# A selective scan: B's diagonal blocks loaded from a DRAM image in place of being built by three engines

## The chip, the cores and the metric

The kernel runs on one core of a Trainium2 chip, alone. Its inputs lie in DRAM at the start and its output has to lie there at the end. The metric is the device time of one execution in microseconds (us), median of several runs. A core has five engines that run their own instruction streams side by side: PE (matrix multiply, TensorE), DVE (VectorE), ACT (ScalarE), POOL (GpSimd) and SP (SyncE, which here only issues transfers). They are ordered among each other by semaphores alone. Transfers issued by an engine are carried out by 16 DMA engines.

## The reference, cut to what matters

The function is a sandwich of three blocks on x of shape (16, 256, 128): half a mixture of experts, a Mamba block, half a mixture of experts. The change lies in the Mamba block:

```python
proj = x @ W_in                                   # 128 -> 2 * 256
raw, gate = split(proj, 2)
h = silu(causal_conv4(raw) + conv_b)
ts, Bmat, C = split(h @ W_x, [64, 80])            # 64, 16 and 16 columns
dt = softplus(ts @ W_dt + b_dt)
dA = exp(dt[..., None] * A)                       # per channel and state n = 0..15
dBu = dt[..., None] * Bmat[:, :, None, :] * h[..., None]
state = dA * state + dBu                          # over the 256 steps of a sequence
y = sum_n(state * C) + h * D
return (y * silu(gate)) @ W_out
```

## The kernel before, in words

The 4096 tokens are taken in eight chunks (`NQ`) of 512 tokens, two sequences each, numbered q from 0. A chunk has 16 steps (`STEPS`), numbered n. A step holds 32 channels by 16 states: 128 partitions are 4 slots of 32 channels, each slot with 4 states taken two at a time, so one step's scan is 128 by 1024.

What one step does, and where it stands in the code:

- PE, `dbu` (L909 to L930): 64 small matmuls (L925) write dBu of a step into one of two pairs of PSUM banks. Their moving operand is a row of `dB`, B's diagonal blocks: for each of 16 states n and 8 groups of 64 tokens a 64 by 64 matrix with B[n, token] on its diagonal and zero elsewhere. A `dbu` waits until the scan of two steps before has read its banks, and is placed two steps ahead of its scan.
- ACT, `decays` (L1161, exponentials at L1173): dA of a step, four steps ahead of the scan. They read `dtR`, dt repeated over slots, which comes through DRAM (`dt_dram`).
- DVE, `scan` (L1298, instruction at L1303): state = dA * state + dBu.
- POOL, `times_c` (L1377, L1385): the product of the state with C, out of `Cf`, which comes through DRAM too (`c_dram`).
- PE, `sum_states` (L945, L949): sums the products over the states with a folding matrix.

Around these steps a chunk's front work (two chunks ahead, called f in the code) and back work (one chunk ahead, called b) is placed by hand at fixed values of n. On PE: `dtu_transposes` at n = 1 and 3, `raw` at 4 and 5, `out_proj` at 6 and 7, `x_proj` at 10, `dt_proj` at 12 and 14, `b_transposes` (L876, L883) at 13, `gates` (L858, L860) at 15. On DVE: `dt` (L1285, L1288) at n = 15 and at n = 0 of the next chunk, `y_out` (L1291, L1295) at 2 and 11, `tap` (L1274, L1282) at 6 to 8. `y_out(q - 1, 1)` at n = 2 needs the last `sum_states` of the chunk before, which PE holds at n = 0 and n = 1, each behind that step's `dbu`. `gates(b, 1)` at n = 15 waits for the second `dt`.

How B's diagonals are made, for one chunk: `x_parts` (L1114, L1120) copies B and C of a chunk from PSUM to the tile `bc` (a slice of R1). PE transposes B's 16 rows (L883), ACT copies the result to `BT` (`bt_copy`, L1135, L1140), and then four blocks k of 128 by 1024 are made as the identity's fold times a broadcast column: k = 0 and 1 by DVE (`diagonal`, L1265, L1270) at n = 0 and 1 of the chunk before (n = 3 and 4 in chunk 0), k = 2 by POOL (L1397, L1400) at n = 9, k = 3 by ACT in 16 pieces of 128 by 64 (L1153, L1157) at n = 0, 1, 7 and 10. `dB` has two buffers, so a block may be written once the `dbu` of two chunks before are done.

SP issues, for each chunk in this order (`mamba_sync`, L796): four loads of `Cf` (L813), four loads of `dtR` for the first half of the channels (`load_rows(b, 0)`, L801, after half of the decays before have read the buffer), four for the second half, two stores of C for the chunk after (L823, after `bc` is written), two stores of dt (L828, after `dt`). Ahead of the scan, the first mixture of experts ends with its last weight loads (`moe_sync`, L344), a wait for the scattered rows and the loads of `YK` (L398).

Of the kernel before, what the change touches and what calls it, by code (L numbers as in the profile page):

```python
# [21 lines left out]
FP = mybir.dt.float32  # L22
# [7 lines left out]
P = 128  # L30
# [70 lines left out]
def macaron(nc, x_in, W_in, conv_w, conv_b, W_x, W_dt, b_dt, A_log, D_w, W_out,  # L101
            gate_w, gate_b, w1, b1, w2, b2, out):
    ctx = ExitStack()
    with ctx:
# [9 lines left out]
        b2_dram = nc.dram_tensor("b2_dram", [3, E, D], BF).ap()  # L114

# [228 lines left out]
        def moe_sync(e, S, f):  # L344
# [46 lines left out]

            e.wait_ge(*S.at("y_psum", PAIRS))
# [403 lines left out]
        def mamba_sync(e):  # L796
# [6 lines left out]

            for b in range(-1, NQ):
                if b >= 0:
                    if b == 0:
                        load_rows(b, 0)
                    wait(e, "c_stored", 32 * (b + 1))
                    wait(e, "prod", STEPS * (b - 1))
                    if b == 0:  # L810
                        e.wait_ge(*F[0].at("sum", 8))
                    for slot in range(SLOTS):
                        e.dma_start(Cf[b % 2][CW * slot:CW * slot + CW].rearrange("p g b t -> p (g b t)"),  # L813
                                    c_dram[b].rearrange("(s g) t -> s (g t)", s=SLOTS)[slot].unsqueeze(0)
                                    .broadcast_to([CW, GS * CH])).then_inc(M("c_loaded"), 16)
                    if b > 0:
                        load_rows(b, 0)
                    load_rows(b, 1)
                f = b + 1
                if f < NQ:  # L820
                    wait(e, "bc", f + 1)
                    for bb in range(2):
                        e.dma_start(c_dram[f].rearrange("n (b k s) -> n b k s", k=4, b=2)[:, bb],  # L823
                                    bc[NS:2 * NS, :].rearrange("n (k b s) -> n b k s", k=4, b=2)[:, bb])\
                            .then_inc(M("c_stored"), 16)
                    for h in range(C2):
                        wait(e, "dt", 2 * f + h + 1)
                        e.dma_start(dt_dram[f, h], DT[:, h, :]).then_inc(M(f"dt_stored{h}"), 16)  # L828
# [10 lines left out]
        def mamba_tensor(e):  # L839
# [36 lines left out]
            def b_transposes(b):  # L876
                wait(e, "bc", b + 1)
                wait(e, "y", 2 * b - 3)
                wait(e, "BT", b)
                if b == 1:  # L880
                    wait(e, "tap", 12)
                for k in range(4):
                    last = nc.tensor.transpose(ps[:, 4, NS * k:NS * k + NS], block_of(bc[0:NS, :], k),  # L883
                                               ident[DTR:DTR + NS, DTR:DTR + NS])
                last.then_inc(M("bt_psum"), 1)
# [23 lines left out]
            def dbu(st):  # L909
# [6 lines left out]
                if n == 0:  # L916
                    wait(e, "diag", 2 * q + 2)
                    wait(e, "diag_pool", q + 2)
                    wait(e, "diag_act", q)
# [12 lines left out]
            def skip(q, h):  # L932
                if h == 0:
                    wait(e, "BT", min(NQ, q + 2))
                    if q >= 1:
                        wait(e, "diag", 2 * min(NQ, q + 2))
# [69 lines left out]
            b_transposes(1)  # L1006
            dbu(0)
            dbu(1)
            for q in range(NQ + 1):
                b, f = q + 1, q + 2  # L1010
                run, prev, back, front = 0 <= q < NQ, q >= 1, 0 <= b < NQ, f < NQ
                for n in range(STEPS):
# [48 lines left out]
                    if n == 13:  # L1061
                        if run:
                            sum_states(q, 1, 0, 1)
                        if front:
                            b_transposes(f)
# [6 lines left out]
        def mamba_scalar(e):  # L1072
# [41 lines left out]
            def x_parts(b):  # L1114
# [3 lines left out]
                wait(e, "bt_psum", b)  # L1118
                wait(e, "c_stored", 32 * b)
                nc.scalar.activation(bc.rearrange("n (k b s) -> n b k s", k=4, b=2),  # L1120
# [14 lines left out]
            def bt_copy(b):  # L1135
                wait(e, "bt_psum", b + 1)
                wait(e, "diag", 2 * b)
                wait(e, "diag_pool", b and b + 1)
                wait(e, "diag_act", b - 1)
# [12 lines left out]

            def diagonal(b, n0, n1):  # L1153
                wait(e, "BT", b + 1)
                wait(e, "dbu", STEPS * (b - 1))
                for n in range(n0, n1):
                    last = nc.scalar.activation(dB[b % 2][:, 3, n, :], fold64[:, :], ACT.Copy, scale=BT[:, 3, n:n + 1])  # L1157
                if n1 == NS:
                    last.then_inc(M("diag_act"), 1)
# [45 lines left out]
            bt_copy(1)  # L1205
# [3 lines left out]
            for q in range(NQ):  # L1209
                b, f = q + 1, q + 2  # L1210
                run, back, front = 0 <= q < NQ, 0 <= b < NQ, f < NQ
                for n in range(STEPS):
# [5 lines left out]
                    if n in (0, 1, 7, 10) and back:  # L1218
                        n0 = 4 * (0, 1, 7, 10).index(n)
                        diagonal(b, n0, n0 + 4)  # L1220
# [20 lines left out]
                    if n == 13 and front:  # L1241
                        bt_copy(f)
# [9 lines left out]
        def mamba_vector(e):  # L1252
# [12 lines left out]
            def diagonal(b, k):  # L1265
                wait(e, "bt_psum", b + 1)
                wait(e, "BT", b + 1)
                column = BT[:, k, :] if b < 2 else ps[:, 4, NS * k:NS * k + NS]
                wait(e, "dbu", STEPS * (b - 1))
# [76 lines left out]
            for q in range(NQ + 1):  # L1346
                b, f = q + 1, q + 2
                run, prev, back, front = 0 <= q < NQ, q >= 1, 0 <= b < NQ, f < NQ
                for n in range(STEPS):
# [7 lines left out]
                    if n - (3 if q == 0 else 0) in (0, 1) and back:  # L1357
                        diagonal(b, n - (3 if q == 0 else 0))
# [17 lines left out]
        def mamba_pool(e):  # L1376
# [20 lines left out]
            def diagonal(b, k):  # L1397
                wait(e, "BT", b + 1)
                wait(e, "dbu", STEPS * (b - 1))
# [4 lines left out]
            for q in range(-2, NQ):  # L1404
                for n in range(STEPS):
                    if n < C2 and q + 1 >= 0 and q + 1 < NQ and q != 0:
                        dtu(q + 1, n)
                    if n == 9 and q + 1 >= 0 and q + 1 < NQ:
                        if q == -1:
                            e.wait_ge(*F[0].at("sum", 8))  # L1410
                            diagonal(0, 3)
                        diagonal(q + 1, 2)
# [178 lines left out]
```

## Time and profile before

| | us |
|---|---|
| median of 3 runs | 773.03 |
| the three runs | 772.39, 773.03, 779.96 |
| span of the profiled execution | 785.4 |
| busy in that span: PE, DVE, POOL, ACT | 661.6, 591.7, 477.3, 446.5 |

The profile is of one execution whose own time is 785.4 us from first to last instruction; what lies around its span is not listed apart. It is 12.4 us above the median of the runs shown. The scan stage runs from 227 to 580 us of it; before it and behind it lie the two mixtures of experts. A row of the timeline has the start, the length, the engine, the line of the code, the operation, the tiles and shapes and the count; brackets at its end hold the idle time before it and what ended that.

### The profile page before, as it was taken

To read this page: it belongs to the slowest core of one execution; us is meant where nothing else is said; L and a number is where in the kernel's file an instruction comes from.
4 is the path that set the end of the run, shared out by engine and by line. 5 is a ranking of instruction groups with operands and counts; after the bars stand their busy time and mean duration, and the time that the engine had idled before them with its cause. 6 is when DMAs were issued, how large, how long until landed. Compare 5 with 4: busy or idle time off the path is not lost.

```text
span 785.4 us, 27833 instructions
## 1 busy us (share of the span) xinstructions
PE 661.6 (84%) x11802; PEld 394.6 (50%) x11802; DVE 591.7 (75%) x1006; ACT 446.5 (57%) x927; POOL 477.3 (61%) x308
## 2 busy tenths in 40 slices
PE   6538999999977989899999989898987169999857
PEld 2524655566654545454544545454546045555547
DVE  7993444443699999999999999999999944435425
ACT  2401554452789889889897989877614004444420
POOL 3004665540148998989899998999950035555520
PEclk8858999999999899999999999999998579999979
DMA  8997999727283250525225250522019978997438
GB/s 272 399 332 216 342 324 303 230 84 275 93 207 81 59 137 21 134 45 137 58 72 123 58 136 13 132 57 58 4 30 393 357 208 311 315 327 248 152 129 315
DMA packets 87061, 141.07 MB, mean 180 GB/s; under 512 B 9443, under 2 KB 34669, under 8 KB 85664
## 3 DMA queue, kind: packets, MB, share of 16 engines
q1 hardware_dynamic: 82528, 126.99, 52.6%
q0 software_dynamic: 4416, 12.39, 4.3%
q8 instruction: 90, 1.47, 0.8%
q14 instruction: 27, 0.22, 0.1%
HBM read 112.02 MB, written 27.57 MB: 178 GB/s over the span
## 4 chain that ended last, share of the span: by engine, by line
PE 58%; DVE 21%; ACT 6%; issue 5%; DMA 4%; another core or an unknown queue 3%; SPq 1%; POOL 0%; DVEq 0%; ACTq 0%; POOLq 0%
PE ps L925 13%; DVE BIG L1303 9%; PE ps L574 7%; PE ps L547 7%; PE ps L949 5%; PE ps L557 4%; PE ps L601 3%; DMA BIG<-y_dram 2%; PE ps L869 2%; PE ps L971 2%; PE ps L894 2%; PE ps L942 2%; ACT BIG L1173 2%; PE ps L537 2%
## 5 line engine op out<-in xcount | busy, mean ns | idle before, releaser
L1385 POOL TENSOR_TENSOR BIG<-BIG,R 128x1024 f32<-128x1024 f32 x127 | 299.7, 2388 | 26.1 <-DVE BIG L1303 25.9
L1303 DVE TENSOR_TENSOR_SCAN BIG<-BIG,ps 128x1024 f32<-128x1024 f32 x128 | 285.7, 2271 | 5.9 <-PE ps L925 4.8
L925 PE MATMUL ps<-BIG,stack 64*32 64x128 f32 x8192 | 151.7, 277 | 30.7 <-DVE BIG L1303 26.8
L925 PEld LDWEIGHTS ps<-BIG,stack 64*32 64x32 f32 x8192 | 116.1, 107 | 109.2 <-DVE BIG L1303 76.7
L771 POOL DMA_INDIRECT R<-xn_dram,tok_idx x64 | 65.1, 1018 | 90.7 <-DVE row_idx L704 70.9
L782 POOL DMA_INDIRECT y_dram<-BIG,row_idx x64 | 64.6, 1010 | 80.6 <-DVE BIG L728 34.9
L1173 ACT ACTIVATE BIG<-R,An 128x510 f32<-128x510 f32 x128 | 84.3, 710 | 5.9 <-DVE BIG L1303 5.8
L1173 ACT ACTIVATE BIG<-BIG,An 128x510 f32<-128x510 f32 x128 | 83.8, 709 | 0.2
L728 DVE COPY BIG<-ps 128x128 f32<-128x128 f32 x64 | 18.4, 288 | 86.1 <-remote 53.0
L413 ACT ACTIVATE BIG<-ps 128x128 f32<-128x128 f32 x64 | 16.9, 265 | 112.0 <-PE ps L537 75.1
L419 ACT ACTIVATE BIG<-BIG 128x512 f32<-128x512 f32 x64 | 40.2, 628 | 70.8 <-DVE BIG L720 62.0
L574 PE MATMUL ps<-BIG 128*64 128x128 f32 x960 | 70.1, 280 | 4.5 <-issue 4.5
L949 PE MATMUL ps<-BIG,fold 128*32 128x512 f32 x512 | 69.1, 613 | 0.2 <-POOL BIG L1385 0.2
L713 DVE COPY BIG<-ps 128x512 f32<-128x512 f32 x64 | 44.0, 687 | 30.4 <-PE ps L547 19.6
L547 PE MATMUL ps<-BIG 128*64 128x512 f32 x240 | 64.6, 617 | 0.6 <-ACT BIG L413 0.6
L557 PEld LDWEIGHTS ps<-ident,BIG 128*128 128x128 f32 x256 | 35.7, 209 | 50.7 <-issue 38.5
L574 PEld LDWEIGHTS ps<-BIG 128*64 128x64 f32 x960 | 52.9, 136 | 10.8 <-issue 6.6
L720 DVE TENSOR_TENSOR BIG<-ps,b1T 128x512 f32<-128x512 f32 x64 | 44.0, 687 | 11.1 <-remote 4.3
L557 PE MATMUL ps<-ident,BIG 128*128 128x128 f32 x256 | 47.8, 309 | 0.0
L1392 POOL TENSOR_TENSOR state_more<-state_more,BIG 128x512 f32<-128x512 f32 x16 | 20.3, 1273 | 32.8 <-DVE state_more L1288 32.8
L428 ACT ACTIVATE BIG<-ident,gate 128x128 f32<-128x128 f32 (+1 forms) x112 | 38.0, 386 | 0.0
L1282 DVE SCALAR_TENSOR_TENSOR BIG<-ps,vcol,BIG 128x506 f32<-128x506 f32 (+2 forms) x48 | 34.8, 738 | 4.0 <-ACT BIG L1093 2.7
(185 smaller groups left out, 957.2 us busy)
## 6 DMA issues: line engine op xcount, KB each, us to landing
BIG<-in_L_ffn_w SPq DMA_DIRECT2D x120, 512.0 KB
y_dram<-zeros SPq DMA_DIRECT2D x6, 2048.0 KB
BIG<-y_dram SPq DMA_DIRECT2D x18, 512.0 KB, 8.9
BIG<-dt_dram SPq DMA_DIRECT2D x32, 256.0 KB, 4.8
R<-c_dram SPq DMA_DIRECT2D x32, 256.0 KB, 4.6
R<-dt_dram SPq DMA_DIRECT2D x32, 256.0 KB, 4.8
xn_dram<-R POOLq DMA_DIRECT2D x2, 2048.0 KB, 11.0
dt_dram<-state_more SPq DMA_DIRECT2D x16, 256.0 KB, 2.1
```

Of the source, the lines that this page charges most:

```text
L547: last = nc.tensor.matmul(ps[a * CAP:(a + 1) * CAP, 1 + s % 2, :], xt[s % 2][:, a * CAP:(a + 1) * CAP], w1s[b][:, a, :], start=True, stop= ...
L557: last = nc.tensor.transpose(ps[:, 3 + s % 2, c * P:(c + 1) * P], hs[s % 2].rearrange("n (p c) -> n c p", c=HC)[:, c, :], ident[:, :])
L574: last = nc.tensor.matmul(ps[a * CAP:(a + 1) * CAP, 5 + s % 2, 0:D], hT[s % 2][:, c, a * CAP:(a + 1) * CAP], w2s[b][:, a, c, :], start=Fal ...
L713: nc.vector.tensor_copy(hs[s % 2], ps[:, 1 + s % 2, :]).then_inc(S("hs"), 1)
L720: nc.vector.tensor_tensor(hb[s % 2].rearrange("p (c n) -> p c n", n=CAP), ps[:, 3 + s % 2, :].rearrange("p (c n) -> p c n", n=CAP), bias, ...
L771: nc.gpsimd.indirect_dma_start(xg[s], None, xn_dram[f], bass.IndirectOffsetOnAxis(tok_idx[:, j:j + 1].bitcast(U32), 0), bounds_check=T - 1 ...
L782: nc.gpsimd.indirect_dma_start(y_dram[f], bass.IndirectOffsetOnAxis(row_idx[:, j:j + 1].bitcast(U32), 0), yo[s], None, bounds_check=K * T ...
L925: last = nc.tensor.matmul(ps[CW * slot:CW * slot + CW, 2 * (st % 2) + b, :] .rearrange("p (g k s) -> p k g s", g=2, k=4)[:, k], dT[q % 2][ ...
L949: last = nc.tensor.matmul(ps[CW * j:CW * j + CW, 4 + h, :], fold32[:, :], prod[(st + j) % RP][:, :, g, :], start=False, stop=(gp == 1 and ...
L1173: last = nc.scalar.activation(dA[:, st % 6, :, g, 1:SEQ], dtR[h][:, j, :].rearrange("p (b t) -> p b t", b=2)[:, :, 1:SEQ], ACT.Exp, scale= ...
L1303: nc.vector.tensor_tensor_scan(state[st % 3], dA[:, st % 6].rearrange("p b g t -> p (b g t)"), ps[:, u:u + 2, :].rearrange("p b n -> p (b ...
L1385: nc.gpsimd.tensor_tensor(prod[st % RP], state[st % 3].rearrange("p (b g t) -> p b g t", b=2, g=2), Cf[q % 2][:, 2 * gp:2 * gp + 2].rearra ...
```

## The change

From chunk 1 on no engine builds B's diagonals. A DRAM tensor `b_dram` of 128 rows of 4096 numbers is filled with zeros once, near the end of the first mixture of experts. For each chunk f from 1 on, SP stores B from `bc` onto the diagonals of that image, in eight transfers of 16 by 64 single numbers, each number to an address of its own. For each chunk b from 1 on, SP loads the image into `dB` in four transfers of 512 KB (one for each k), which wait until 0, 6, 8 and 10 of the preceding chunk's `dbu` are done. The zeros off the diagonals are never overwritten. Chunk 0's diagonals are built as before. Waits on `BT` and the diagonals go from PE and ACT; `dbu` of a chunk's first step waits for the loads, and `x_parts` waits until the diagonal stores of the chunk before it, which read `bc`, have landed.

```diff
+        b_dram = nc.dram_tensor("b_dram", [P * 4096 + 64], FP).ap()
+        b_rows = b_dram[0:P * 4096].rearrange("(p x) -> p x", x=4096)
+        b_diagonal = [b_dram[64 * 4096 * b:64 * 4096 * b + 64 * 4097].rearrange("(s x) -> s x", x=4097)[:, 0:4096]
+                      .rearrange("s (k n t) -> k n s t", k=4, n=NS)[:, :, :, 0] for b in range(2)]
...
+            if f == 0:
+                e.dma_start(b_rows.rearrange("p (r c) -> p r c", c=128),
+                            zeros[:, :].unsqueeze(1).broadcast_to([P, 32, 128])).then_inc(M("b_zeroed"), 16)
             e.wait_ge(*S.at("y_psum", PAIRS))
...
+            def store_diagonals(f):
+                wait(e, "b_zeroed", 16)
+                wait(e, "b_loaded", 64 * (f - 1))
+                for bb in range(2):
+                    for k in range(4):
+                        e.dma_start(b_diagonal[bb][k], bc[0:NS, :].rearrange("n (k b s) -> n b k s", k=4, b=2)[:, bb, k],
+                                    allow_slow_non_contiguous=True).then_inc(M("b_stored"), 16)
+
+            def load_diagonals(b, k):
+                if k == 0:
+                    wait(e, "b_stored", 16 * 8 * b)
+                wait(e, "dbu", STEPS * (b - 1) + (0, 6, 8, 10)[k])
+                e.dma_start(dB[b % 2][:, k].rearrange("p n s -> p (n s)"), b_rows[:, 1024 * k:1024 * k + 1024])\
+                    .then_inc(M("b_loaded"), 16)
...
                     if b > 0:
+                        load_diagonals(b, 0)
                         load_rows(b, 0)
+                        for k in range(1, 4):
+                            load_diagonals(b, k)
                     load_rows(b, 1)
...
+                    if f > 0:
+                        store_diagonals(f)
                     for h in range(C2):
...
-                    wait(e, "diag", 2 * q + 2)
-                    wait(e, "diag_pool", q + 2)
-                    wait(e, "diag_act", q)
+                    wait(e, "diag", 2)
+                    wait(e, "diag_pool", 2)
+                    wait(e, "b_loaded", 64 * q)
...
-                        if front:
-                            b_transposes(f)
...
+                wait(e, "b_stored", 16 * 8 * (b - 1))
...
-                    if n in (0, 1, 7, 10) and back:
-                        n0 = 4 * (0, 1, 7, 10).index(n)
-                        diagonal(b, n0, n0 + 4)
...
-                    if n == 13 and front:
-                        bt_copy(f)
...
-                    if n - (3 if q == 0 else 0) in (0, 1) and back:
-                        diagonal(b, n - (3 if q == 0 else 0))
...
-                        diagonal(q + 1, 2)
```

On DVE, where chunk 1 goes over to chunk 2, before (L1303 is a scan, L1288 `dt`, L1270 `diagonal`, L1295 `y_out`):

```order
L1288 SCALAR_TENSOR_TENSOR state_more<-ps,state_more 128x512
L1303 SCALAR_TENSOR_TENSOR BIG<-BIG,ps 128x1024
L1288 SCALAR_TENSOR_TENSOR state_more<-ps,state_more 128x512
L1270 TENSOR_TENSOR BIG<-fold,ps 128x1024
L1303 SCALAR_TENSOR_TENSOR BIG<-BIG,ps 128x1024
L1270 TENSOR_TENSOR BIG<-fold,ps 128x1024
L1303 SCALAR_TENSOR_TENSOR BIG<-BIG,ps 128x1024
L1295 TENSOR_TENSOR BIG<-ps,BIG 128x512
```

And DVE at the same place after the change (L1305 is the scan, L1290 `dt`, L1297 `y_out`):

```order
L1290 SCALAR_TENSOR_TENSOR state_more<-ps,state_more 128x512
L1305 SCALAR_TENSOR_TENSOR BIG<-BIG,ps 128x1024
L1290 SCALAR_TENSOR_TENSOR state_more<-ps,state_more 128x512
L1305 SCALAR_TENSOR_TENSOR BIG<-BIG,ps 128x1024 x2
L1297 TENSOR_TENSOR BIG<-ps,BIG 128x512
```

The two diagonals between the second `dt` and `y_out` are gone, and two scans stand there back to back.

On SP, between the stores of a chunk and the second half of its `dtR`, before (L823 stores C, L828 stores dt, L813 loads `Cf`, L801 loads `dtR`; names behind "waits" are semaphores):

```order
L823 DMA c_dram<-R 16x4x64 [waits m_bc]
L823 DMA c_dram<-R 16x4x64
L828 DMA dt_dram<-state_more 128x512 [waits m_dt] x2
L813 DMA R<-c_dram 32x2048 [waits m_prod,m_c_stored]
L813 DMA R<-c_dram 32x2048 x3
L801 DMA BIG<-dt_dram 32x4x512 [waits m_dA,m_dt_stored0]
L801 DMA BIG<-dt_dram 32x4x512 x3
L801 DMA R<-dt_dram 32x4x512 [waits m_dA,m_dt_stored1]
```

And SP there after the change (L851 stores C, L819 stores the diagonals, L858 stores dt, L838 loads `Cf`, L826 loads the diagonals, L811 loads `dtR`):

```order
L851 DMA c_dram<-R 16x4x64
L819 DMA b_dram<-R 16x64x1 [waits m_b_loaded,m_b_zeroed]
L819 DMA b_dram<-R 16x64x1 x7
L858 DMA dt_dram<-state_more 128x512 [waits m_dt] x2
L838 DMA R<-c_dram 32x2048 [waits m_prod,m_c_stored]
L838 DMA R<-c_dram 32x2048 x3
L826 DMA BIG<-b_dram 128x1024 [waits m_dbu,m_b_stored]
L811 DMA BIG<-dt_dram 32x4x512 [waits m_dA,m_dt_stored0]
L811 DMA BIG<-dt_dram 32x4x512 x3
L826 DMA BIG<-b_dram 128x1024 [waits m_dbu] x3
L811 DMA R<-dt_dram 32x4x512 [waits m_dA,m_dt_stored1]
```

Eight stores of single numbers (16 by 64, the last size 1) stand ahead of the stores of dt, and the first load of the image, with its wait for those stores, stands ahead of the loads of `dtR`.

## Rows read from the trace of the kernel before

**Rows 1.** The page: shares by engine in the chain that ended last.

```profile
PE 58%; DVE 21%; ACT 6%; issue 5%; DMA 4%; another core or an unknown queue 3%; SPq 1%; POOL 0%; DVEq 0%; ACTq 0%; POOLq 0%
```

**Rows 2.** Busy time in one period: length; PE, PEld, DVE, ACT, POOL; clock, DMA share, GB/s.

```profile
306.90:351.60 44.70, 41.06 (x1143) 22.30 (x1143) 43.94 (x29) 39.26 (x74) 41.78 (x20) 1.00 0.37 87
```

**Rows 3.** Who waited for whom, 227 to 580: total us, times, longest.

```profile
PEld ps L925 <- DVE BIG L1303: 76.7, 70, 2.6
...
PE ps L925 <- DVE BIG L1303: 26.8, 27, 2.3
...
DVE BIG L1303 <- PE ps L925: 4.8, 10, 0.9
```

**Rows 4.** Timeline of DVE where chunk 1 goes over to chunk 2.

```profile
321.80 0.69 DVE L1288 SCALAR_TENSOR_TENSOR state_more<-ps,state_more 128x512 f32<-128x512 f32 x1 [0.31 <-ACT state_more L1133]
322.40 1.21 DVE L1270 TENSOR_TENSOR BIG<-fold,ps 128x1024 f32<-128x1024 f32 x1
323.53 2.28 DVE L1303 TENSOR_TENSOR_SCAN BIG<-BIG,ps 128x1024 f32<-128x1024 f32 x1
325.73 1.20 DVE L1270 TENSOR_TENSOR BIG<-fold,ps 128x1024 f32<-128x1024 f32 x1
326.84 2.28 DVE L1303 TENSOR_TENSOR_SCAN BIG<-BIG,ps 128x1024 f32<-128x1024 f32 x1
329.04 0.67 DVE L1295 TENSOR_TENSOR BIG<-ps,BIG 128x512 f32<-128x512 f32 x1
```

**Rows 5.** Timeline of PE over the same stretch.

```profile
317.24 0.42 PE L883 MATMUL ps<-ident,R 16*128 16x16 f32 x4
317.59 1.16 PE L925 MATMUL ps<-BIG,stack 64*32 64x128 f32 x64
...
322.54 1.13 PE L860 MATMUL ps<-R,Wg 128*128 128x512 f32 x2 [0.60 <-DVE state_more L1288]
323.60 1.16 PE L925 MATMUL ps<-BIG,stack 64*32 64x128 f32 x64
324.68 1.06 PE L949 MATMUL ps<-BIG,fold 128*32 128x512 f32 x8
325.87 1.16 PE L925 MATMUL ps<-BIG,stack 64*32 64x128 f32 x64
326.95 1.06 PE L949 MATMUL ps<-BIG,fold 128*32 128x512 f32 x8
```

**Rows 6.** Timeline of DVE in chunk 0: its first diagonal.

```profile
237.56 3.01 DVE L1270 TENSOR_TENSOR BIG<-fold,BT 128x1024 f32<-128x1024 f32 x1
240.49 2.27 DVE L1303 TENSOR_TENSOR_SCAN BIG<-BIG,ps 128x1024 f32<-128x1024 f32 x1
```

**Rows 7.** Timelines of ACT (`bc` written) and of SP in one period.

```profile
312.22 0.59 ACT L1120 ACTIVATE R<-ps 32x512 f32<-32x512 f32 x1
312.84 1.33 ACT L1173 ACTIVATE BIG<-BIG,An 128x510 f32<-128x510 f32 x2
...
314.75 0.90 SPq L823 DMA_DIRECT2D c_dram<-R  x2
...
331.65 1.74 SPq L801 DMA_DIRECT2D BIG<-dt_dram  x4
...
357.53 1.33 ACT L1173 ACTIVATE BIG<-BIG,An 128x510 f32<-128x510 f32 x2
```

**Rows 8.** Transfers: the SP queue's packets; the stretch that fills `y_dram` (columns as Rows 2).

```profile
q1 hardware_dynamic: 82528, 126.99, 52.6%
...
BIG<-dt_dram SPq DMA_DIRECT2D x32, 256.0 KB, 4.8
...
47.00:66.00 19.00, 8.77 (x106) 7.21 (x107) 13.86 (x24) 0.00 (x0) 0.48 (x1) 0.59 1.06 307
```

**Rows 9.** Timeline of SP at the end of the first mixture of experts.

```profile
156.45 0.41 SPq L352 DMA_DIRECT2D BIG<-in_L_ffn_w  x1
180.74 8.39 SPq L398 DMA_DIRECT2D BIG<-y_dram  x15
```

More of the change, by code:

```diff
@@ L877, in b_transposes @@
                 wait(e, "bc", b + 1)
[L878 to L881, printed above, removed]
                 for k in range(4):
@@ L933, in skip @@
                 if h == 0:
-                    wait(e, "BT", min(NQ, q + 2))
-                    if q >= 1:
-                        wait(e, "diag", 2 * min(NQ, q + 2))
+                    wait(e, "BT", 1)
                     wait(e, "y", 2 * q - 1)
@@ L1005, in mamba_tensor @@
             dt_proj(1, 1)
-            b_transposes(1)
             dbu(0)
@@ L1060, in mamba_tensor @@
                             dt_proj(f, 0)
-                    if n == 13:
-                        if run:
-                            sum_states(q, 1, 0, 1)
-                        if front:
-                            b_transposes(f)
+                    if n == 13 and run:
+                        sum_states(q, 1, 0, 1)
                     if n == 14 and front:
@@ L1117, in x_parts @@
                 nc.scalar.activation(ts[0:DTR, :], ps[0:DTR, x_bank(b), :], ACT.Copy)
-                wait(e, "bt_psum", b)
+                wait(e, "bt_psum", min(1, b))
                 wait(e, "c_stored", 32 * b)
+                wait(e, "b_stored", 16 * 8 * (b - 1))
                 nc.scalar.activation(bc.rearrange("n (k b s) -> n b k s", k=4, b=2),
@@ L1136, in bt_copy @@
                 wait(e, "bt_psum", b + 1)
-                wait(e, "diag", 2 * b)
-                wait(e, "diag_pool", b and b + 1)
-                wait(e, "diag_act", b - 1)
                 nc.scalar.activation(BT[:, :, :], ps[:, 4, 0:4 * NS].rearrange("p (k n) -> p k n", k=4), ACT.Copy)\
@@ L1151, in x_copy @@
                     .then_inc(M("x"), 1)
[L1153 to L1159, printed above, removed]
             def decays(st):
@@ L1204, in mamba_scalar @@
             softplus_rest(1, 1)
-            bt_copy(1)
             decays(2)
@@ L1265, in diagonal @@
             def diagonal(b, k):
-                wait(e, "bt_psum", b + 1)
                 wait(e, "BT", b + 1)
-                column = BT[:, k, :] if b < 2 else ps[:, 4, NS * k:NS * k + NS]
-                wait(e, "dbu", STEPS * (b - 1))
+                column = BT[:, k, :]
                 nc.vector.tensor_tensor(dB[b % 2][:, k], fold64[:, :].unsqueeze(1).broadcast_to([P, NS, 64]),
@@ L1398, in diagonal @@
                 wait(e, "BT", b + 1)
-                wait(e, "dbu", STEPS * (b - 1))
                 nc.gpsimd.tensor_tensor(dB[b % 2][:, k], fold64[:, :].unsqueeze(1).broadcast_to([P, NS, 64]),
@@ L1407, in mamba_pool @@
                         dtu(q + 1, n)
[L1408 to L1411, printed above, removed]
-                        diagonal(q + 1, 2)
+                    if n == 9 and q == -1:
+                        e.wait_ge(*F[0].at("sum", 8))
+                        diagonal(0, 3)
+                        diagonal(0, 2)
                     if 0 <= STEPS * q + n < STEPS * NQ - 1:
```

## The prediction, made before the changed kernel ran

> **What bounds the kernel now.** I read the chain that ended last first. PE holds 58% of it and DVE 21% [rows 1], so on that view alone taking work from DVE would buy little. The chain is an average over three stages, though, and this change touches one, the scan, which repeats every 44.7 us (ACT's first exponential of a new chunk's decays starts at 312.84, and one chunk later at 357.53 [rows 7]). So I read one period by busy time next: DVE 43.94 of 44.70 us, POOL 41.78, PE 41.06, ACT 39.26, DMA share 0.37 [rows 2]. DVE is full, and the next two engines are only 2 to 3 us behind it. The table of waits settles which of PE and DVE waits for the other: PE waited for DVE's scans 76.7 us (at weight loads) and 26.8 us (at matmuls) over the stage, DVE for PE's dBu only 4.8 us [rows 3]. The chain names PE so often because PE releases the next scan, not because it is the longer one. The scan stage is DVE's, with PE close behind, and PE's order inside a chunk must be walked through.
>
> **What the change removes, and what of it counts.** For chunks 1 to 7, so seven times: two DVE diagonals, one of POOL, 16 small ones of ACT, four PE transposes and ACT's copy of them.
>
> DVE. Where a chunk goes over to the next, the diagonals take 1.13 us (322.40 to 323.53) and 1.11 us (325.73 to 326.84) [rows 4]. Just ahead of them the second `dt` stood idle 0.31 us for ACT's softplus [rows 4]; that waits for PE's `dt_proj`, which the four transposes hold up by 0.35 us (317.24 to 317.59) [rows 5]. With them gone I take this idle to vanish. DVE alone could therefore start `y_out` at 329.04 - 0.31 - 1.13 - 1.11 = 326.49.
>
> PE is late next. `y_out` of the old chunk needs the last `sum_states`, and PE reaches it only after a fixed run that begins when the second `dt` ends: `gates`, `dbu`, sum, `dbu`, sum. Today `dt` ends at 322.40 and `gates` starts 0.14 later [rows 4, 5]. Moved up by 0.31, `gates` starts at 322.23. Then 1.06 (`gates`, 322.54 to 323.60), 1.08 (`dbu`, 323.60 to 324.68), 1.06 (the sum's own length), 1.08 (325.87 to 326.95) and 1.06 again [rows 5] end at 327.57, and with the same 0.14 of signalling `y_out` starts at 327.71. Both `dbu` find their banks free: the scan that the second one waits for would end at 324.3. So a boundary gains 329.04 - 327.71 = 1.33 us of DVE's 2.55, and `y_out` shows a new wait of about 1.2 us for PE's sum. Behind it the chunk runs in its old order with everything moved up alike. There are six such boundaries (chunk 1 to chunk 6 as the running one): 8.0 us. The ends for one are 0.35 us (if only PE's transposes count) and 2.55.
>
> Chunk 0 has its two diagonals at n = 3 and 4, and the first takes 2.93 us there (237.56 to 240.49) [rows 6]. With 1.11 for the second, DVE gives up 4.04; the ends are nothing and 4.04. As at the other boundaries I take about half: 2.0.
>
> POOL's diagonal and ACT's work come off engines with room, 2.9 and 5.4 us of a period [rows 2]; I count them at nothing. If POOL is late anywhere, losing this helps it.
>
> **What it adds.** (a) The zero fill of 2 MB. The fill of `y_dram` is the same transfer three times over and ran at 307 GB/s [rows 8], so this takes 2.1 MB / 307 = 6.8 us. SP issues it after 156.45 + 0.41 and has nothing to do until 180.74 [rows 9]: hidden by 17 us; without that cover it would cost 6.8.
>
> (b) The loads: four of 512 KB for a chunk, 2.1 MB, 6.8 us of the DMA engines at that rate. The last is released by `dbu` 10, placed at n = 7, and needed at n = 14, seven steps of about 2.7 us later. A landing of dt took 4.8 us [rows 8]. Nothing.
>
> (c) The stores: 8 x 16 x 64 = 8192 pieces of 4 bytes for a chunk, 512 for each of 16 DMA engines. No such transfer is in this trace. Lower end: nothing on the path. For the price of a piece the nearest row is the `y_dram` fill, whose pieces are 512 bytes into DRAM too: 307 GB/s over 512 bytes and 16 engines is 26.7 ns for a piece [rows 8]. The upper one is the mean of all packets of SP's queue, 0.526 x 16 x 785.4 us / 82528 = 80 ns at 1.5 KB each [rows 8]. So 512 pieces take 13.7 to 41 us. I take 13.7, as the row with the kindest size and the same direction. What hides them: `bc` is written at 312.22, SP finishes the stores of C at 314.75 + 0.90 = 315.65 [rows 7] and can start. Behind the stores stand on SP the stores of dt, `Cf`, and, by the new wait, the first image load and the loads of `dtR`. `dtR` is due when ACT starts the next chunk's decays, 312.84 + 44.7 = 357.5; with 1.74 us to issue [rows 7] and 4.8 to land [rows 8] it must be issued by 351. That leaves 35 us, or 68 ns for a piece. By occupancy it is tighter: a period of 43.4 us less today's 0.37 x 44.7 = 16.5 [rows 2] less 6.8 for the loads leaves 20 us, 39 ns for a piece. At 26.7 ns the stores fit both.
>
> The Trainium skill's page "DMA: Bandwidth & Descriptors" (Rules for kernel authors) speaks against such a store: a last dimension with a stride becomes one descriptor for each element, and it should be rearranged to be contiguous. Its section on bandwidth gives a floor of about 10.5 ns for a packet; an estimate from that figure, 512 x 10.5, is 5.4 us, which would be hidden as 13.7 is.
>
> **The sum.** 8.0 + 2.0 = 10.0 us less. Against the profiled execution, 785.4 - 10.0 = 775.4; that one ran 12.4 us above the median of the runs shown, and since the sum is a difference I set it against the median: 773.0 - 10.0 = 763.0 us.
>
> **The rivals.**
>
> Slower: the stores do not drain in time. Place: SP's queue between the stores of C and the first image load; from 39 ns a piece on by occupancy (68 at the latest), SP waits for `b_stored`, the loads of `dtR` behind it come late, ACT's decays and then the scans wait. Half way between the two rows, at 53 ns, stores (27.3) plus other traffic (16.5 + 6.8) make a period of 50.6 us instead of 44.7, six times over: +35, so 808 us. At 80 ns it would be 64.3 a period and about 890. For it: no row shows 4 byte pieces, and SP's transfers are in one queue. Against it: the row of like direction is at half the price. The Trainium skill's same page (Specifications) has small transfers, under 512 bytes, do a read-modify-write, and this is the rule behind this rival; no row here shows a piece that small carrying data.
>
> No change: PE is as full as DVE, so the diagonals' time turns wholly into waits for PE. Then only the 0.35 us of transposes counts, 6 x 0.35 = 2.1: 771 us. For it: 41.06 of 44.70 busy and 58% of the chain [rows 1, 2]. Against it: 103 us of waits of PE for DVE [rows 3].
>
> More: the sums do not hold `y_out` up, and all of DVE's time is won: 6 x 2.55 + 4.04 = 19.3, so 754 us. Against it: the walk on PE above, which rests on rows of the very place.
>
> **How the numbers follow.** The forecast gets 0.60, the late stores 0.15, PE full 0.15, all of DVE's time 0.10. A measurement of this kernel can tell about 1%, 7.7 us, from no change. Faster by more: forecast and the last rival, 0.70; within: 0.15; slower: 0.15. The range leaves out the late stores and the far half of the last rival, so about 0.2: 756 to 772 us.
>
> **What would show it.** Right: a period of 43.2 to 43.5 us; no L1270 rows after chunk 0; DVE's `y_out` at n = 2 waiting about 1.2 us for PE's sum; `dt` no longer waiting for ACT; SP's first image load issued before or with the old time of the `dtR` loads, about 17 us after the stores of C; no wait of PE for a load of the image. Wrong: SP waiting long for stores into `b_dram`, ACT's exponentials waiting for `dt_dram` loads, a DMA share near 0.9 through the scan, or a period of 44.4 or more with PE never idle. If the period is near 42.2, the walk on PE was wrong. The zero fill would show as a later first load of `YK` than 24 us after the last weight load.

## The result, and the profile after

The change made the kernel slower: 801.4 us median (795.4 to 811.0, 4 runs) against 775.9 for the kernel before in the same call, a ratio of 1.033 with a 95% interval of 1.028 to 1.038. One of the four, 811.0, was an execution in a slower state, and the middle of the other three is 798.8. The forecast was 763, range 756 to 772. The profiled execution of after took 795.4 us with a span of 793.7.

The page first: the chain by engine (beside [rows 1]) and two DMA queues (beside [rows 8]).

```profile
q1 hardware_dynamic: 148912, 144.00, 64.8%
...
q8 instruction: 90, 1.47, 0.8%
...
PE 66%; DVE 15%; issue 8%; DMA 4%; POOL 3%; ACT 3%; SPq 1%; POOLq 0%; DVEq 0%; ACTq 0%
```

DVE lost 6 points of the chain, PE and "issue" gained 11: the chain now runs through PE, and through time in which no wait is named. One period of after (columns as [rows 2]):

```profile
315.70:361.60 45.90, 42.05 (x1140) 22.71 (x1140) 42.14 (x26) 35.07 (x56) 39.23 (x19) 1.00 0.61 131
```

DVE, POOL and ACT each lost the work that was to go (DVE 43.94 to 42.14), yet the period is 1.2 us longer than [rows 2]'s, and this is the shortest of the five whole ones, which average 48.1 us. No engine is full, and the DMA share of 0.61 is not full either. The table of waits over the scan (as [rows 3]), and behind it two rows of the same table of the kernel before, where PE's `dbu` is L925:

```profile
PEld ps L951 <- issue: 75.7, 85, 3.9
...
PEld ps L951 <- DVE BIG L1305: 49.2, 49, 2.2
...
PE ps L951 <- issue: 25.0, 18, 3.6
...
DVE BIG L1305 <- PE ps L951: 20.1, 17, 5.6
...
PE ps L951 <- DVE BIG L1305: 13.4, 17, 1.9
...
DVE BIG L1297 <- PE ps L973: 9.3, 7, 3.1
...
PE ps L931 <- issue: 4.4, 1, 4.4
...
DVE BIG L1305 <- ACT BIG L1183: 3.3, 3, 1.5
```

```profile
PEld ps L925 <- issue: 29.9, 40, 1.2
...
PE ps L925 <- issue: 2.4, 4, 0.9
```

Against [rows 3] the roles have turned: PE's waits for DVE fell from 76.7 and 26.8 to 49.2 and 13.4, DVE's for PE's dBu (line 951 here) rose from 4.8 to 20.1. And PE's matmuls stood 25.0 us for nothing that the profile names, where the kernel before has 2.4. ACT, which the rival of late stores would have starved, held the scans up for 3.3 us only. DVE at the boundary (beside [rows 4]):

```profile
318.67 0.69 DVE L1290 SCALAR_TENSOR_TENSOR state_more<-ps,state_more 128x512 f32<-128x512 f32 x1 [0.65 <-ACT state_more L1154]
319.28 2.28 DVE L1305 TENSOR_TENSOR_SCAN BIG<-BIG,ps 128x1024 f32<-128x1024 f32 x1
322.50 2.29 DVE L1305 TENSOR_TENSOR_SCAN BIG<-BIG,ps 128x1024 f32<-128x1024 f32 x1 [0.94 <-issue]
325.55 0.69 DVE L1297 TENSOR_TENSOR BIG<-ps,BIG 128x512 f32<-128x512 f32 x1 [0.77 <-PE ps L973]
```

The diagonals are gone, and `y_out` starts 6.9 us after `dt` (325.55 - 318.67) instead of 7.2 [rows 4]. PE a little later (beside [rows 5]):

```profile
328.49 0.84 PE L951 MATMUL ps<-BIG,stack 64*32 64x128 f32 x35 [0.75 <-DVE BIG L1305]
330.03 0.66 PE L951 MATMUL ps<-BIG,stack 64*32 64x128 f32 x29 [0.69 <-issue]
...
335.20 0.62 PE L951 MATMUL ps<-BIG,stack 64*32 64x128 f32 x18
336.70 0.91 PE L951 MATMUL ps<-BIG,stack 64*32 64x128 f32 x46 [0.87 <-issue]
...
381.00 0.65 PE L951 MATMUL ps<-BIG,stack 64*32 64x128 f32 x28
384.17 1.01 PE L951 MATMUL ps<-BIG,stack 64*32 64x128 f32 x36 [2.52 <-issue]
385.11 1.93 PE L973 MATMUL ps<-BIG,fold 128*32 128x512 f32 x8
```

This is the row to learn from. A `dbu` is 64 matmuls alike, with every wait at its head; in [rows 5] each runs through as x64. Here they break off after 35, 18 and 28, where no semaphore is asked for, and stand for 0.7 to 2.5 us. What is missing in the middle of such a group is not data.

The last row shows a second loss. Eight matmuls of a sum take 1.93 us there for 1.06 in [rows 5], because the granted clock had fallen to 0.50, the lower of its two levels (1.2 GHz in place of 2.4). Three of the five stretches at that clock in after's scan (columns as [rows 2]) begin in or just behind PE's three longest stops, of 2.52, 4.41 and 3.61 us:

```profile
384.72:388.13 3.41, 3.41 (x24) 0.73 (x12) 2.86 (x2) 0.00 (x0) 0.49 (x1) 0.50 0.47 143
473.46:480.29 6.83, 3.50 (x38) 2.03 (x46) 2.06 (x1) 1.81 (x3) 4.76 (x3) 0.50 1.06 244
531.49:538.32 6.83, 5.62 (x75) 2.66 (x76) 3.58 (x2) 1.33 (x2) 2.71 (x2) 0.50 0.27 79
```

SP, and then the landings (beside [rows 7, 8]):

```profile
307.53 0.90 SPq L851 DMA_DIRECT2D c_dram<-R  x2
308.53 9.93 SPq L819 DMA_DIRECT2D b_dram<-R  x8
...
324.15 0.35 SPq L826 DMA_DIRECT2D BIG<-b_dram  x1
328.00 2.03 SPq L811 DMA_DIRECT2D BIG<-dt_dram  x4
330.76 13.38 SPq L826 DMA_DIRECT2D BIG<-b_dram  x3
```

```profile
BIG<-b_dram SPq DMA_DIRECT2D x28, 512.0 KB, 6.3
...
BIG<-dt_dram SPq DMA_DIRECT2D x32, 256.0 KB, 6.1
```

The eight stores were issued in 9.93 us, and nothing behind them was late enough to keep ACT, and a scan behind it, waiting for more than the 3.3 us above. The fill of the image, where the first mixture of experts ends (beside [rows 9]):

```profile
148.46 0.41 SPq L359 DMA_DIRECT2D BIG<-in_L_ffn_w  x1
148.92 0.58 SPq L400 DMA_DIRECT2D b_dram<-zeros  x1
172.97 8.21 SPq L408 DMA_DIRECT2D BIG<-y_dram  x15
```

24.5 us from the last weight load to the first load of YK, 24.3 before.

### The profile page after: what moved, and what is told of

It is laid out like the page before. It is cut to its first block, busy times and chain, and to the rows that moved or that the text cites. A ratio compares the mean times of both kernels' runs of the same rounds, so it can differ in the third digit from the quotient of the medians.

```text
span 793.7 us, 27661 instructions
## 1 busy us (share of the span) xinstructions
PE 669.0 (84%) x11774; PEld 398.3 (50%) x11774; DVE 585.0 (74%) x992; ACT 419.7 (53%) x808; POOL 463.1 (58%) x301
## 3 DMA queue, kind: packets, MB, share of 16 engines
q8 instruction: 90, 1.47, 0.8%
## 4 chain that ended last, share of the span: by engine, by line
PE 66%; DVE 15%; issue 8%; DMA 4%; POOL 3%; ACT 3%; SPq 1%; POOLq 0%; DVEq 0%; ACTq 0%
PE ps L951 15%; PE ps L557 8%; PE ps L584 8%; PE ps L973 6%; PE ps L567 5%; DVE BIG L1305 5%; PE ps L611 3%; POOL BIG L1385 3%; DMA BIG<-y_dram 2%; PE ps L547 2%; PE ps L920 2%; PE ps L885 2%; PE ps L890 2%; PE ps L899 2%; PE ps L525 2%
## 5 line engine op out<-in xcount | busy, mean ns | idle before, releaser
L1305 DVE TENSOR_TENSOR_SCAN BIG<-BIG,ps 128x1024 f32<-128x1024 f32 x128 | 286.9, 2274 | 31.9 <-PE ps L951 21.6
L951 PE MATMUL ps<-BIG,stack 64*32 64x128 f32 x8192 | 161.6, 280 | 40.2 <-issue 25.7
L951 PEld LDWEIGHTS ps<-BIG,stack 64*32 64x32 f32 x8192 | 120.6, 107 | 130.2 <-issue 77.4
L1183 ACT ACTIVATE BIG<-BIG,An 128x510 f32<-128x510 f32 x128 | 82.0, 708 | 0.3
L973 PE MATMUL ps<-BIG,fold 128*32 128x512 f32 x512 | 70.7, 626 | 0.5 <-DVE BIG L1315 0.5
L584 PE MATMUL ps<-BIG 128*64 128x128 f32 x960 | 65.7, 279 | 0.0
L584 PEld LDWEIGHTS ps<-BIG 128*64 128x64 f32 x960 | 51.2, 136 | 4.0
L567 PE MATMUL ps<-ident,BIG 128*128 128x128 f32 x256 | 47.8, 309 | 0.0
```

The lines of the kernel that those rows point to most:

```text
L567: last = nc.tensor.transpose(ps[:, 3 + s % 2, c * P:(c + 1) * P], hs[s % 2].rearrange("n (p c) -> n c p", c=HC)[:, c, :], ident[:, :])
L584: last = nc.tensor.matmul(ps[a * CAP:(a + 1) * CAP, 5 + s % 2, 0:D], hT[s % 2][:, c, a * CAP:(a + 1) * CAP], w2s[b][:, a, c, :], start=Fal ...
L951: last = nc.tensor.matmul(ps[CW * slot:CW * slot + CW, 2 * (st % 2) + b, :] .rearrange("p (g k s) -> p k g s", g=2, k=4)[:, k], dT[q % 2][ ...
L973: last = nc.tensor.matmul(ps[CW * j:CW * j + CW, 4 + h, :], fold32[:, :], prod[(st + j) % RP][:, :, g, :], start=False, stop=(gp == 1 and ...
L1183: last = nc.scalar.activation(dA[:, st % 6, :, g, 1:SEQ], dtR[h][:, j, :].rearrange("p (b t) -> p b t", b=2)[:, :, 1:SEQ], ACT.Exp, scale= ...
L1305: nc.vector.tensor_tensor_scan(state[st % 3], dA[:, st % 6].rearrange("p b g t -> p (b g t)"), ps[:, u:u + 2, :].rearrange("p b n -> p (b ...
```

## The experiments

Three theories. **Starved PE**: PE runs out of instructions. They come in 16 KB packets on the queue called q8 (90 packets, 1.47 MB; 90 x 16384 bytes over PE's 23,548 matmuls and weight loads is 62.6 bytes each; within the scan there is one packet for every 254 of them, in before as in after), and the added transfers hold these packets up. **Late rows**: SP or the landings of dt's rows come late, and ACT and DVE with them. **Walk wrong**: the engines' relief was never there. Later **Bytes** joined: the cost goes by what is moved, wherever it is put.

All in one table. "Stage" runs from the first scan to the end of the last, in the profiled run, "chunks" are chunk 0, the mean of 1 to 5, chunk 6, chunk 7 (start of a chunk's first scan to the next one's); "PE idle" is the row of PE's `dbu` matmuls waiting for issue. Each row's stage, chunks and idle come from one trace.

| kernel | median us | ratio to before (95%) | stage | chunks | PE idle |
|---|---|---|---|---|---|
| before (profiled) | 773.0 | 1 | 350.6 | 46.9, 44.8, 41.5, 38.4 | 2.4 |
| after | 801.4 | 1.033 (1.028 to 1.038) | 372.9 | 47.8, 48.1, 47.3, 37.2 | 25.0 |
| neither | 769.3 | 0.995 (0.993 to 0.997) | 341.2 | 43.1, 44.1, 40.3, 37.2 | 5.1 |
| loads only | 780.1 | 1.008 (1.004 to 1.011) | 356.6 | 43.4, 46.2, 45.2, 37.2 | 12.2 |
| stores only | 790.2 | 1.023 (1.020 to 1.026) | 359.6 | 47.0, 46.7, 40.6, 38.6 | 12.9 |
| before + stores | 784.2 | 1.013 (1.009 to 1.017) | 364.5 | 47.1, 47.4, 42.4, 37.9 | 13.8 |
| stores as rows | 769.7 | 0.995 (0.993 to 0.998) | 347.9 | 46.4, 44.2, 41.6, 38.7 | 6.1 |
| stores spaced | 777.8 | 1.009 (1.005 to 1.013) | 349.3 | 48.7, 43.9, 44.1, 37.2 | 11.1 |
| neither, no fill | 765.6 | 0.990 (0.986 to 0.994) | 340.5 | 43.5, 44.2, 39.0, 37.2 | 3.0 |
| loads spaced | 768.0 | 0.994 (0.990 to 0.997) | 344.3 | 43.7, 44.2, 41.3, 38.5 | 5.7 |
| all spaced | 785.5 | 1.013 (1.007 to 1.019) | 365.4 | 47.2, 47.1, 45.5, 37.3 | 13.8 |
| DVE's two, spaced | 786.1 | 1.015 (1.010 to 1.020) | 360.7 | 44.0, 46.8, 44.5, 38.0 | 13.6 |
| every load spaced | 773.7 | 1.000 (0.998 to 1.002) | 349.1 | 48.0, 44.0, 44.0, 37.2 | 8.9 |

**Neither, loads only, stores only.** Three parts of the change.

```diff
 neither:     -store_diagonals(f)   -load_diagonals(b, k)   (and their waits)
 loads only:  -store_diagonals(f)   (loads wait for the fill alone)
 stores only: -load_diagonals(b, k) (stores wait for the stores before)
```

> The changed kernel without its diagonal stores and image loads; B's blocks of chunks 1 to 7 are left as they lie in SBUF, so dBu of these chunks is not the reference's. Three theories. Starved PE: the new transfers delay PE's instruction stream (in the changed kernel PE stood 25 us at matmuls and 76 us at weight loads with nothing but 'issue' as the cause, before 2.4 and 30), and the engines' relief alone is worth what was predicted: about 10 us below the kernel before, 763 to 769 us against 776, 'issue' idle of PE in the scan back under 5 us at matmuls, a period near 43.4. Late rows: the SP queue delivers dtR and Cf late behind the stores; it gives the same here. Walk wrong: PE's own order eats the whole gain whatever the transfers do: 775 or more.

> The image loads stay (of an image that remains zero, so B counts as zero from chunk 1 on), the diagonal stores are left out. Starved PE: the loads are half or more of the added bytes and most of the added engine time, so 'issue' idle remains at a good part: 775 to 790 us. Late rows: without stores nothing on SP is held up, so it falls to the run without either: 763 to 769.

> The diagonal stores stay, the image loads are left out (B's blocks stale from chunk 1 on). Starved PE: the pieces of 4 bytes drain in about 9 us a chunk, so a smaller part of the 'issue' idle remains, 768 to 785 us. Late rows: nothing waits for the stores except the next chunk's copy of B, so 763 to 769.

Waits of neither, and its DVE at the same boundary; then one row of loads only and one of stores only:

```profile
DVE BIG L1290 <- PE ps L967: 5.6, 7, 1.1
PE ps L945 <- issue: 5.1, 9, 1.2
...
DVE BIG L1298 <- PE ps L945: 2.5, 7, 0.9
```

```profile
319.57 0.69 DVE L1290 TENSOR_TENSOR BIG<-ps,BIG 128x512 f32<-128x512 f32 x1 [0.75 <-PE ps L967]
```

```profile
PE ps L949 <- issue: 12.2, 12, 3.1
```

```profile
PE ps L947 <- issue: 12.9, 17, 1.9
```

The relief is there: the stage is 9.4 us shorter (350.6 to 341.2; 7.9 against a second trace of before, below) and DVE waits 0.8 us a chunk for PE's sum. The loads cost 10.8 us (780.1 - 769.3) and the stores 20.9; 769.3 + 10.8 + 20.9 = 801.0, well within after's runs (795.4 to 811.0). So both terms that the prediction set at nothing carry the loss, and each adds some 7 to 8 us of PE's idle. Walk wrong falls.

**Before with the stores.** The eight stores and the fill added to the kernel before, whose engines keep building the diagonals.

```diff
+store_diagonals(f)   # behind the stores of C; nothing reads the image
```

> The kernel before, its engines building all diagonals, plus the zero fill and the diagonal stores, which nobody reads. Starved PE: the stores alone cost time, though PE has some 3 us of slack in a period to hide stalls in: 776 to 790, with PE's 'issue' idle up. Late rows: the stores end long before dtR's loads are due, so no change: 776 within 3.

10.0 us more (1.013), so about half of what the same stores cost where DVE's diagonals are gone. I read this as PE's stalls being taken up in part by the slack it has there; no run tried that reading, but PE's idle is as long there (13.8 and 12.9).

**Stores as rows, stores spaced, and neither without the fill.** In the first two there are still no loads. As rows, each store's 1024 numbers go out as 16 rows of 256 bytes instead of 1024 pieces of 4 bytes, and no longer to the diagonals. Spaced, the pieces stay and the eight stores wait for steps that lie apart.

```diff
 as rows:
-e.dma_start(b_diagonal[bb][k], bc...[:, bb, k])
+e.dma_start(b_rows[64*bb:64*bb+NS, 1024*k:1024*k+64], bc...[:, bb, k])
 spaced:
+wait(e, "dbu", STEPS*(f-2) + (14, 15, 17, 18, 20, 21, 23, 24)[i])
```

> The run with stores alone (790 us against 769 with neither), its eight transfers a chunk kept with their waits and their 32 KB, but each going to 16 rows of 256 bytes in the image in place of 1024 single numbers: 128 pieces a chunk for 8192. B's blocks stale from chunk 1 on. Starved PE by the pieces: the cost goes, 769 to 773. Cost of eight more transfers on SP, their waits or the wait of the copy of B: it stays at 785 to 793.

> The run with stores alone, the eight stores of single numbers no longer in one burst: each waits for one or two steps of dBu more than the last, so that they spread over about 11 of the 16 steps. B's blocks stale from chunk 1 on. If PE's instruction fetch suffers from the burst (a queue of pieces ahead of it): 772 to 780, 'issue' idle of PE at half. If each piece costs alike wherever it lies: 786 to 793.

> The run with neither stores nor loads, without the zero fill of the image too (B's blocks stale from chunk 1 on). It gained 5 us in its time though its scan stage was 9 us shorter than that of the kernel before in the traces. If the fill is the difference (its 2 MB collide with the end of the first mixture of experts): 763 to 766. If the fill is hidden as I took it: 768 to 771, as with it, and the missing 4 us lie elsewhere.

Same bytes, same transfers, same waits as rows, and the whole 20.9 us is gone (769.7): what costs is that B goes out as single numbers. Their number, their size and their scattered places changed together, so which of the three it is stays open. Spaced, 12.4 of the 20.9 us come back with all pieces kept, and three chunks run undisturbed. One of them:

```profile
315.40:358.65 43.25, 40.87 (x1139) 22.16 (x1138) 41.86 (x27) 35.31 (x57) 39.93 (x19) 1.00 0.49 90
```

This is the period of 43.2 to 43.5 that was forecast. What is left sits in chunk 0, into which fall all eight stores for chunk 1, the first three for chunk 2 and dt's rows, and in chunks 5 and 6. Neither without the fill is 3.7 us under neither; the intervals just overlap, and neither trace shows what the fill would delay, so its price stays open between 0 and 4 us.

**Before again**, a second trace of the kernel before.

> The kernel before, unchanged, for a second profile beside these runs: a scan stage of 350 us as in the first (all theories); first scan near 220 to 224 us instead of 227.6, since the first profile ran 12 us above the median.

Span 770.7, stage 349.1, chunk 0 45.9, PE's idle for issue from the first scan on 0.7 us: small in this trace too.

**When the fetch comes.** The records of q8 can be laid beside PE's stops (times in us, read from the packets of the traces; C's load is the 1 MB that fills `Cf` at a chunk's start):

```text
kernel              16 KB fetch moved   PE goes on   fetch before it started
after               327.17 to 328.52    330.03       320.2
after               333.94 to 335.28    336.70       327.2
after               381.60 to 382.94    384.17       373.3
loads only          517.71 to 518.74    520.20
stores spaced       237.28 to 238.57    240.10
DVE's two, spaced   326.60 to 327.81    329.26       317.2
```

Each time PE goes on 1.2 to 1.5 us after the packet has landed. That holds beyond these rows: of the 20 stops of PE of more than 0.5 us in after's scan, 17 end 1.2 to 1.7 us behind a packet, the other three 2.1 to 3.6. The fetch is late and not PE: between the fetches at 320.2 and 327.2 PE started 428 matmuls and weight loads, between 317.2 and 326.6 in DVE's two 460, and in the kernel before at the same place (321.3 to 329.0) 301, where 254 go to a packet. And the records of the data packets show what ran ahead of it: in the 3 us before the fetch began, the 16 DMA engines were full with loads at 15 of the 20 stops (a busy share of 0.91 to 1.06); at the other five, 4 byte pieces were draining at a share of 0.42 to 0.61.

What the stops cost can be added up. Stops inside the `dbu` groups (more than 0.2 us between the starts of two neighbouring matmuls) sum to 3.4 us in before, 7.9 in neither, 16.2 with the loads, 19.1 with the stores and 30.1 in after. The stage ran at half the clock for 10.2, 6.1, 18.0, 18.1 and 27.3 us. As an estimate, a stretch at half the clock loses half its length: against neither this gives 14.3 us for the loads, 17.2 for the stores and 32.8 for after, and their stages are 15.4, 18.4 and 31.7 us longer.

In the kernel before, at the five starts of a chunk from 279 to 458 us, the fetches on either side of C's load lie 7.2 to 7.7 us apart (the load takes 5 us, and the second fetch comes as it ends), and PE does not stop there. In DVE's two (below) these gaps are 8.3 to 9.4 us. The gap alone does not decide: in after's chunk 6 PE stood 3.6 us (to 532.70) where the fetches were 7.1 us apart.

**Loads spaced, all spaced, DVE's two.** Loads alone as eight halves, one for a step, behind dt's rows; the whole change so, with one store for a step; and the kernel before with only DVE's two diagonals taken from the image.

```diff
 loads spaced (gates of the halves):
-wait(e, "dbu", STEPS*(b-1) + (0, 6, 8, 10)[k])
+wait(e, "dbu", STEPS*(b-1) + (6, 7, 8, 9, 10, 11, 12, 13)[2*k+i])
 all spaced: stores at (14 to 21), halves at (7, 8, 9, 10, 11, 12, 12, 13)
 DVE's two:  four stores at (14, 16, 18, 20), four halves at (7, 9, 11, 12)
```

> Loads alone, without B's stores (so the image holds zeros off chunk 0 and the states of chunks 1 to 7 are not computed), as in the run of loads alone (780.1 us, +10.8 us on the run with neither), but each 512 KB transfer in two halves, one half for each of eight scan steps, and all of them behind dt's first rows instead of one ahead of them and three in a row behind. Same bytes, same 4 KB-a-row order halved to 2 KB pieces. Starved PE (a burst of transfers keeps PE's instruction fetch waiting, so it goes by the length of the burst): +2 to +6 us on the run with neither, 771 to 776, and PE's idle time with nothing but issue named in the scan stage down from 12.2 to 5 to 8 us. Bytes (the cost goes by what is moved, wherever it is put): 778 to 783, no change. Late rows (the image load ahead of dt's first rows delays them, ACT and so DVE): 769 to 771, with PE's issue idle unchanged at about 12.

> The whole change with nothing left out, but the eight stores of a chunk go out one per scan step (in the eight steps behind the copy of the chunk's B) instead of in a row, and the four loads as eight halves, one per scan step behind dt's first rows. Starved PE: 769.3 of neither, +8.5 as the stores alone cost when spaced, +2 to +6 for the loads: 779 to 785, against 801.4 for the change as made; steady chunks 43.3 to 44.5 us long against 45.9 to 50.1. Bytes: 798 to 803, as the change. Late rows: 769 to 775.

> The kernel before with only the two diagonals that VectorE builds taken from the image (four stores of 1024 pieces and four transfers of 256 KB a chunk, one per step or two); GpSimd and ScalarE build theirs as before, and TensorE's four transposes and ScalarE's copy of them stay. Nothing is left out. Starved PE with VectorE as the bound: VectorE's relief as in neither up to the four transposes that PE keeps (-4 to -7 on before), half the pieces and half the bytes spaced out (+3 to +6): 771 to 776, within 0.5% of before. Bytes: half of the change's cost of 32 us stays, 782 to 788. If the relief came from GpSimd, ScalarE and TensorE instead of VectorE: 777 to 781, above before.

The wait row of loads spaced, and PE in DVE's two behind C's load, which SP issued at 319.08 right behind a store at 318.62:

```profile
PE ps L949 <- issue: 5.7, 7, 2.4
```

```profile
326.50 0.63 PE L959 MATMUL ps<-BIG,stack 64*32 64x128 f32 x21 [0.74 <-DVE BIG L1336]
329.26 1.22 PE L959 MATMUL ps<-BIG,stack 64*32 64x128 f32 x43 [2.14 <-issue]
```

Spaced, 2 MB of loads a chunk cost nothing at all (768.0, neither 769.3): below even what Starved PE gave, and its idle row is back at 5.7. For the loads Bytes falls. Late rows had the time nearly right and the idle row wrong. All spaced missed its band by a little (785.5 for 779 to 785). DVE's two missed badly: half the pieces in half as many stores, and 786.1, dearer than all eight stores alone spaced otherwise. That time lies in the band of Bytes (782 to 788); the next run decides against it. Its stop recurs in chunks 1 to 5 behind C's load, 1.4 to 2.1 us long; the fetch before that load's first packet was 3.2 to 3.5 us ahead of it, where the kernel before has 2.4 to 2.8, and the next one began as the load ended. So the place costs, not the count alone, and the tight place is C's load.

**Every load spaced.** The whole change; C's four transfers also go one by one.

```diff
+wait(e, "dbu", STEPS*(b-1) + (3, 4, 6, 8)[slot])    # C's load
 stores at (14, 15, 17, 18, 20, 21, 23, 24), halves at (9, 9, 10, 10, 11, 11, 12, 13)
```

> The whole change with nothing left out, its eight stores spaced as in the run of spaced stores alone, its loads as eight halves behind them (two a step at first), and C's 1 MB load, which in every kernel so far goes out in one row of four transfers of 256 KB at the chunk's start, also spaced, one transfer per step or two. Starved PE, with the fetch held back by C's transfer as by the added ones: 769.3 of neither, less than the +8.5 of spaced stores, nothing for the loads: 769 to 776, and no gap of PE with only issue named over 1.5 us behind C's load. Starved PE with C's load not part of it: 777 to 785, as the run with all spaced (785.5) or the stores alone (777.8). Bytes: 798 to 803.

One period, and PE's two longest stops of the stage, in chunk 0 and in the middle of chunk 6:

```profile
315.08:359.19 44.11, 40.85 (x1139) 22.11 (x1140) 41.98 (x26) 35.33 (x57) 39.76 (x19) 1.00 0.60 136
```

```profile
240.12 0.43 PE L962 MATMUL ps<-BIG,stack 64*32 64x128 f32 x10 [1.57 <-issue]
...
511.88 0.29 PE L962 MATMUL ps<-BIG,stack 64*32 64x128 f32 x1 [3.61 <-issue]
```

773.7 us, some 25 us under the change as made (798.8), with every piece and byte of it, and level with the kernel before. Bytes (798 to 803) falls for the whole change. The DMA share is 0.60, where after's period had 0.61. The stops of chunks 1 to 5 are at most 0.72 us. Chunks 0 and 6 still cost 8.5 us against neither (48.0 and 44.0 for 43.1 and 40.3). Stores and loads lie at other steps here than in all spaced, so the 11.8 us between the two are not C's load alone; against stores spaced, whose stores lie at the same steps, this run has all the loads on top and C's load spaced, and takes 4.1 us less. No run spaced C's load in the kernel before. No version with the whole image beat the kernel before.

## Why the prediction was wrong

- **The relief of the engines: near in sum, and in part by luck.** Forecast 10.0 us; neither's stage is 9.4 us shorter (7.9 against the second trace of before), its time 5.0 us (7.9 without the fill). The split was off, and its errors cancel: chunk 0 gave 3.8 for 2.0 (2.8 by the second trace), the boundaries about 0.7 each for 1.33, the last two chunks 1.2 each (1.0 and 0.3) for nothing. PE's stops are longer even in neither than in before (7.9 us for 3.4), which takes from the relief. Undisturbed periods of 43.25 us confirm the walk through PE, and `y_out` waits for PE's sum as forecast, 0.8 us for 1.2. That `dt` would no longer wait for ACT was wrong: it does, four times and 2.6 us in neither. The 103 us of waits held against the rival of a full PE add two rows that tell of the same stops: 26.7 of the 26.8 us at matmuls lie within the 76.7 at weight loads.
- **The stores' drain: right.** 18 ns a piece by the trace of after (512 pieces for each engine between 311.0 and 320.2 us), under the 26.7 taken; a piece's own record is about 9 ns, so the engines were busy for half of that time. SP and dt's rows were on time. The fill's packets ran for 8.3 us where 6.8 was forecast; `YK`'s loads came no later, and its price stays open as said above. Small pieces that carry data were there to be priced: the page of before counts 9443 packets under 512 bytes, C's stores of 256 bytes a piece among them. The rival of late stores gave 808 us and 801 was measured, but that is chance: neither SP nor ACT was late.
- **The step that failed** stands under (b), "Nothing", and under (c), where "what hides them" was asked of SP's queue and of the DMA engines' share of time, and of nothing else.
- **How far the cause is shown.**
## What to carry to other kernels

What helped here was to space transfers out, those that were there before included, and to send rows in place of single numbers; halving the pieces (DVE's two) did not help by itself, and no spacing brought a gain over the kernel before.

## What the runs showed of the hardware

PE's program came at one 16 KB packet per 5 us of scan. Where PE also waited for DVE, gaps between fetches of 7.2 to 7.7 us around C's load did not stop it (the kernel before); at 8.3 to 9.4 us it stopped for 1.4 to 2.1 (DVE's two). In and behind stops of 2.5 to 4.4 us in after the granted clock was 0.50 for 3.4 to 6.8 us. 8192 stores of 4 bytes drained in some 9 us, 18 ns a piece for an engine, and yet cost 3 us a chunk (20.9 / 7) on a path that never waited for them. 2 MB of loads a chunk cost 10.8 us in all as four transfers, three of them in a row, and nothing as eight halves a step apart.
